# Experts' last weights read in place by register, a split last projection, and unread matmuls on TensorE in a two-block transformer kernel

**Profile.** The page is one execution under the profiler, slowest core; times in us unless marked ns, Lnnn a source line. Parts: engine busy times, 40 slices in busy tenths (PEclk is TensorE's granted clock), DMA queues, the critical chain, the costliest instruction groups (busy, mean ns, idle before and its releaser), DMA issues.

```text
span 1804.4 us, 39731 instructions
## 1 busy us (share of the span) xinstructions
PE 1603.7 (89%) x15479; PEld 628.7 (35%) x15479; DVE 1532.8 (85%) x1816; ACT 1344.7 (75%) x2636; POOL 419.1 (23%) x805
## 2 busy tenths in 40 slices
PE   6794989365598999999999999999999999999998
PEld 5453853254495222222222222222222222222224
DVE  4762637758845999999999999999999999999983
ACT  3112647315442698999999999999999999999995
POOL 3372027426300002223132021420111202101020
PEclk9896989757797799999999999999999999999999
DMA  7214121303031001011011010110101101101111
GB/s 247 62 53 129 56 60 52 116 10 86 15 56 39 4 6 29 15 30 31 13 30 24 12 24 6 25 22 8 23 9 21 25 5 25 18 12 24 30 30 42
DMA packets 89579, 68.66 MB, mean 38 GB/s; under 512 B 32176, under 2 KB 78032, under 8 KB 89392
## 3 DMA queue, kind: packets, MB, share of 16 engines
q1 hardware_dynamic: 77872, 48.00, 10.7%
q0 software_dynamic: 11520, 18.12, 4.8%
HBM read 25.20 MB, written 23.18 MB: 27 GB/s over the span
## 4 chain that ended last, share of the span: by engine, by line
DVE 56%; PE 6%; issue 4%; DMA 2%; SPq 1%; POOL 0%; ACT 0%; POOLq 0%; DVEq 0%
DVE at_tops L1730 55%; PE bank L1602 2%; PE bank L1618 2%; DMA at_shiftT<-at_shift 1%; DMA queries<-at_shiftT 1%; DVE at_neg L1723 1%; PE bank L1590 0%; SPq L1441 0%; PE bank L1638 0%; PE bank L1636 0%; PE bank L1639 0%; SPq L1350 0%; DVE inverses L1336 0%; PE bank L1647 0%; SPq L1454 0%
## 5 line engine op out<-in xcount | busy, mean ns | idle before, releaser
L1730 DVE TENSOR_REDUCE at_tops<-bank 128x1 f32<-128x1024 f32 x1024 | 1171.4, 1215 | 15.9 <-PE bank L1590 15.1
L1692 ACT ACTIVATE experts_then_probs<-bank 128x512 f32<-128x512 f32 x2048 | 1104.9, 599 | 102.9 <-PE bank L1602 83.0
L1590 PE MATMUL bank<-keys,queries 64*128 64x512 bf16 x2048 | 631.5, 389 | 26.6 <-DVE at_tops L1730 21.2
L1618 PE MATMUL bank<-experts_then_probs,values 128*32 128x256 f32 x8192 | 642.2, 391 | 0.0
L1602 PE MATMUL bank<-queries,keys 64*128 64x512 bf16 x2048 | 623.9, 383 | 5.9 <-DMA queries<-at_shiftT 5.9
L1618 PEld LDWEIGHTS bank<-experts_then_probs,values 128*32 128x32 f32 x8192 | 167.9, 108 | 413.2 <-ACT experts_then_probs L1692 341.0
L1602 PEld LDWEIGHTS bank<-queries,keys 64*128 64x128 bf16 x2048 | 123.0, 93 | 424.3 <-ACT experts_then_probs L1692 385.6
L1509 POOL CAST at_shift<-at_neg 128x8 bf16<-128x8 f32 x64 | 12.2, 191 | 921.7 <-DVE at_neg L1723 921.7
L1590 PEld LDWEIGHTS bank<-keys,queries 64*128 64x128 bf16 x2048 | 116.4, 94 | 74.3 <-DVE at_tops L1730 68.6
L870 POOL DMA_DIRECT2D keys<-operand_parts x168 | 86.7, 524 | 1.4 <-issue 1.3
L289 POOL DMA_INDIRECT sorted_pairs<-g_rows,pair_slot x64 | 62.0, 969 | 45.2 <-DVE pair_slot L534 26.0
(11 more groups left out here) (257 smaller groups left out, 1385.0 us busy)
## 6 DMA issues: line engine op xcount, KB each, us to landing
queries<-operand_parts SPq DMA_DIRECT2D x192, 32.0 KB
keys<-operand_parts POOLq DMA_DIRECT2D x168, 32.0 KB
sorted_pairs<-zeros SPq DMA_DIRECT2D x16, 288.0 KB, 3.3
xnT<-at_sumsT SPq DMA_DIRECT2D x240, 8.0 KB
ep_slots<-sorted_pairs SPq DMA_DIRECT2D x4, 768.0 KB, 7.9
made_of_pairs<-ep_slots SPq DMA_DIRECT2D x4, 768.0 KB, 3.7
queries<-at_shiftT SPq DMA_DIRECT2D x192, 2.0 KB
sorted_tokens<-zeros SPq DMA_DIRECT2D x8, 312.0 KB, 3.4
```

The lines of the kernel that those rows point to most:

```text
L1590: mm = nc.tensor.matmul(bank[:, unit_bank(u) + a % WIDE, :], queries[pair % 2][rows, at:at + P], keys[pair % 2][rows, kb * CHUNK:(kb + 1) ...
L1618: mm = nc.tensor.matmul(bank[32 * j:32 * j + 32, O_BANK, 0:HALF], values[pair % 2][:, kt, h, :], probs[:, s % PR, q * HALF:(q + 1) * HALF] ...
L1692: nc.scalar.activation(probs[:, s % PR, :], bank[:, bank_of(n, s), :], ACT.Exp).then_inc(p_ready, 1)
L1730: nc.vector.tensor_reduce(tops[:, m % 2, h * TPC + qt, kb // WIDE:kb // WIDE + 1], bank[:, at:at + WIDE, :].rearrange("p b n -> p (b n)"), ...
```

**Old kernel.**

| what | us |
|---|---|
| time, median of 3 (1802.75 to 1803.92) | 1802.87 |
| the profiled execution: its own time, its span | 1806.11, 1804.4 |
| PE busy, DVE busy, ACT busy in the span | 1603.7, 1532.8, 1344.7 |
| the maxima of the attention (L1730), 1024 instructions | 1171.4 |

**Computes.**

```python
xn = _layernorm(x, axis=-1)
s = _L0_attn_ref(xn, ...)                 # relu features, k^T v, division by the norm
g = _silu(_L0_ffn_ref(xn, ...))           # top 2 of 8: relu(xs @ W1[e] + b1[e]) @ W2[e] + b2[e], hidden 256
x = x + s * g
xn = _layernorm(x, axis=-1)
s = _L1_attn_ref(xn, ...)                 # softmax(q k^T) v over 2048 keys, then @ wo.T
g = _silu(_L1_ffn_ref(xn, ...))           # top 1 of 8: relu(x @ W1[e]) @ W2[e], hidden 512
x = x + s * g
```

**Change tried.** In both experts' stages the second product's weights are no longer copied: TensorE loads the expert's number into a register of its own and reads them where they lie (for that the first block's table has its biases ahead of the second weights). In the second stage DVE copies only the first weights, and waits for the hidden product that used the ring's place instead of the second product. Ahead of each norm's transposes TensorE runs 48 transposes into a bank that nothing reads. In the attention's last chunk scores are taken head by head for each key tile, the projection is split in two, the part of the first seven head pairs (`project_pairs`) and that of the last (`project_last`), and 20 unread transposes stand ahead of the last part.

```diff
@@ normalise, TensorE
+            for _ in range(UNREAD):          # UNREAD = 48
+                nc.tensor.transpose(bank[:, 7, 0:P], k.ident[:, :], k.ident[:, :])
             for g in range(GROUPS):
@@ sorted_pairs_of_experts
-        wt = sb("weights", [P, R, STRIDE0])
+        B1_AT, B2_AT, W2_AT = HIDDEN0, HIDDEN0 + HB, HIDDEN0 + HB + D
+        wt = sb("weights", [P, R, W2_AT])
...
+            def weights_of(j):
+                return pe.value_load(r0.weight_at[0:1, j:j + 1])
...
-                    mm = nc.tensor.matmul(bank[:, Y_BANK + u, 0:D], hT[:, u, i * P:(i + 1) * P], wt[:, u, W2_AT + i * D:W2_AT + (i + 1) * D],
+                    mm = nc.tensor.matmul(bank[:, Y_BANK + u, 0:D], hT[:, u, i * P:(i + 1) * P], WB[:, bass.ds(at + (W2_AT + i * D), D)],
...
             for j in range(SLOT_TILES0):
+                at = weights_of(j)
...
-                made(j)
+                made(j, at)
...
-                nc.vector.tensor_copy(wt[:, j % R, :], WB[:, bass.ds(at, STRIDE0)]).then_inc(w_ready, 1)
+                nc.vector.tensor_copy(wt[:, j % R, :], WB[:, bass.ds(at, W2_AT)]).then_inc(w_ready, 1)
@@ sorted_experts (TensorE as above, with W2[:, bass.ds(at + i * D, D)])
             for j in range(SLOT_TILES):
...
                 if j >= R:
-                    dve.wait_ge(y_ready, j - R + 1)
-                nc.vector.tensor_copy(w1[:, u, :], W1[:, bass.ds(at, r.hidden)]).then_inc(w1_ready, 1)
-                nc.vector.tensor_copy(w2[:, u, :], W2[:, bass.ds(at, HB * D)]).then_inc(w2_ready, 1)
+                    dve.wait_ge(h_ready, j - R + 1)
+                nc.vector.tensor_copy(w1[:, j % R, :], W1[:, bass.ds(ahead, r.hidden)]).then_inc(w1_ready, 1)
+                if j + 1 < SLOT_TILES:
+                    ahead = weights_of(j + 1)
@@ softmax_attention
-        keys_of = lambda s: s // G * 2 + s % 2
+        tile_of = lambda n, s: (s % 2, s // 2) if n == NCHUNKS - 1 else (head_of(s), s // G * 2 + s % 2)
...
-                pe.wait_ge(p_ready, n * S + G * g + 3 + half)
+                coupled = n == NCHUNKS - 1
+                pe.wait_ge(p_ready, n * S + G * g + (2 + 2 * half if coupled else 3 + half))
...
+            def project_pairs(c):
+                pe.wait_ge(k.attn_scaled, QC + c + 1)
+                pe.wait_ge(gated, QC)
+                if c:
+                    pe.wait_ge(last_scaled, c)
+                for t in range(TPC):
+                    at = (QC + c) * CHUNK + t * P
+                    nc.tensor.matmul(bank[:, project_bank(QC + c), t * P:(t + 1) * P], attnT[0:ROWS, at:at + P], w.woT[0:ROWS, :],
+                                     start=(t == 0), stop=False, skip_group_check=True)
+
+            def project_last(c):
+                pe.wait_ge(last_scaled, c + 1)
+                for t in range(TPC):
+                    mm = nc.tensor.matmul(bank[:, project_bank(QC + c), t * P:(t + 1) * P], last_rows[:, c, t % 2 * P:(t % 2 + 1) * P],
+                                          w.wo_last[:, t // 2, :], start=False, stop=True, skip_group_check=True)
+                mm.then_inc(projected, 1)
...
-            ending.update({(NCHUNKS - 1, 16 + 5 * c): (project, QC + c) for c in range(QC - 1)})
+            ending.update({(NCHUNKS - 1, 15 + 4 * c): (project_pairs, c) for c in range(QC)})
+            ending.update({(NCHUNKS - 1, 17 + 4 * c): (project_last, c) for c in range(QC - 1)})
...
             spread_sums(QC - 1)
-            project(2 * QC - 1)
+            for _ in range(20):
+                nc.tensor.transpose(bank[:, S_BANK + 1, 0:P], k.ident[:, :], k.ident[:, :])
+            project_last(QC - 1)
```

More of the change, by code:

```diff
@@ L132, in normalise @@
     x, xnT, bank = k.x, k.xnT, k.bank
+    UNREAD = 48
     with ExitStack() as ctx:
@@ L589, in sorted_pairs_of_experts @@
         group = lambda g: slots[:, FROM[g]:FROM[g + 1], :]
-        W2_AT, B1_AT, B2_AT = HIDDEN0, HIDDEN0 + HB * D, HIDDEN0 + HB * D + HB
         @block.sync
@@ L622, in hidden, with made @@
                 mm.then_inc(h_ready, 1)
-            def made(j):
+            def weights_of(j):
+                return pe.value_load(r0.weight_at[0:1, j:j + 1])
+            def made(j, at):
                 u = j % R
@@ L648, in weights_of @@
             def weights_of(j):
-                return dve.value_load(r0.weight_at[0:1, j:j + 1], min_val=0, max_val=(EXPERTS - 1) * STRIDE0)
+                return dve.value_load(r0.weight_at[0:1, j:j + 1])
             def fetch(j, at):
-                nc.vector.tensor_copy(wt[:, j % R, :], WB[:, bass.ds(at, STRIDE0)]).then_inc(w_ready, 1)
+                nc.vector.tensor_copy(wt[:, j % R, :], WB[:, bass.ds(at, W2_AT)]).then_inc(w_ready, 1)
             for j in range(R - 1):
@@ L1204, in sorted_experts @@
         w1 = sb("w1", [P, R, r.hidden])
-        w2 = sb("w2", [P, R, HB * D])
         hT = sb("hT", [P, R, HB * P])
-        (rows_cleared, rows_ready, x_turned, xT_out, w1_ready, w2_ready, h_ready, h_out, y_ready, y_out) = (
-            sem(n) for n in ("rows_cleared", "rows_ready", "x_turned", "xT_out", "w1_ready", "w2_ready", "h_ready", "h_out", "y_ready",
+        (rows_cleared, rows_ready, x_turned, xT_out, w1_ready, h_ready, h_out, y_ready, y_out) = (
+            sem(n) for n in ("rows_cleared", "rows_ready", "x_turned", "xT_out", "w1_ready", "h_ready", "h_out", "y_ready",
                              "y_out"))
@@ L1253, in hidden, with weights_of, made @@
                 mm.then_inc(h_ready, 1)
-            def made(j):
+            def weights_of(j):
+                return pe.value_load(r.weight_at[0:1, j:j + 1])
+            def made(j, at):
                 u = j % R
                 pe.wait_ge(h_out, j + 1)
-                pe.wait_ge(w2_ready, j + 1)
                 if j >= R:
@@ L1261, in made @@
                 for i in range(HB):
-                    mm = nc.tensor.matmul(bank[:, Y_BANK + u, 0:D], hT[:, u, i * P:(i + 1) * P], w2[:, u, i * D:(i + 1) * D],
+                    mm = nc.tensor.matmul(bank[:, Y_BANK + u, 0:D], hT[:, u, i * P:(i + 1) * P], W2[:, bass.ds(at + i * D, D)],
                                           start=(i == 0), stop=(i == HB - 1))
                 mm.then_inc(y_ready, 1)
+            pe.wait_ge(k.experts_in, 32)
             turn(0)
@@ L1290, in _, with weights_of @@
             dve.wait_ge(k.experts_in, 32)
+            def weights_of(j):
+                return dve.value_load(r.weight_at[0:1, j:j + 1])
+            ahead = weights_of(0)
             for j in range(SLOT_TILES):
-                u = j % R
-                at = dve.value_load(r.weight_at[0:1, j:j + 1], min_val=0, max_val=(EXPERTS - 1) * r.hidden)
                 if j >= R:
-                    dve.wait_ge(y_ready, j - R + 1)
-                nc.vector.tensor_copy(w1[:, u, :], W1[:, bass.ds(at, r.hidden)]).then_inc(w1_ready, 1)
-                nc.vector.tensor_copy(w2[:, u, :], W2[:, bass.ds(at, HB * D)]).then_inc(w2_ready, 1)
+                    dve.wait_ge(h_ready, j - R + 1)
+                nc.vector.tensor_copy(w1[:, j % R, :], W1[:, bass.ds(ahead, r.hidden)]).then_inc(w1_ready, 1)
+                if j + 1 < SLOT_TILES:
+                    ahead = weights_of(j + 1)
         @block.scalar
@@ L1599, in score @@
                 free_bank(n, s)
-                rows = head_rows(head_of(s))
-                at = keys_of(s) * P
+                h, kt = tile_of(n, s)
+                rows = head_rows(h)
+                at = kt * P
                 nc.tensor.matmul(bank[:, bank_of(n, s), :], keys[pair % 2][rows, at:at + P],
@@ L1616, in weigh @@
                     q, h = divmod(j, 2)
-                    s = G * g + 2 * h + half
+                    s = G * g + (2 * half + h if coupled else 2 * h + half)
                     mm = nc.tensor.matmul(bank[32 * j:32 * j + 32, O_BANK, 0:HALF], values[pair % 2][:, kt, h, :],
@@ L1624, in project @@
             def project(i):
-                c = i - QC
                 pe.wait_ge(k.attn_scaled, i + 1)
[L1627 to L1631, removed]
+                pe.wait_ge(m_out, NCHUNKS * UNITS)
                 for t in range(TPC):
                     at = i * CHUNK + t * P
[L1634 to L1640, removed]
+                    mm = nc.tensor.matmul(bank[:, project_bank(i), t * P:(t + 1) * P], attnT[:, at:at + P], w.woT[:, :], start=True, stop=True)
+                mm.then_inc(projected, 1)
[13 more added lines that the diff above has]
+                                          w.wo_last[:, t // 2, :], start=False, stop=True, skip_group_check=True)
                 mm.then_inc(projected, 1)
@@ L1852, in build @@
         blocks = hidden0 // P
-        w2_at, b1_at, b2_at = hidden0, hidden0 + blocks * D, hidden0 + blocks * D + blocks
+        b1_at, b2_at, w2_at = hidden0, hidden0 + blocks, hidden0 + blocks + D
         late_loads = [(of_expert[:, :, 0:hidden0], a["L0_ffn_W1"].rearrange("e d h -> d e h")),
```

(2 more changed lines are left out.)

**Outcome.** Change in run time: +2.1%.

The changed kernel takes 1842.16 us (median of 4, 1838.66 to 1843.19), the kernel before 1802.81 us; the ratio is 1.0214, with a 95% interval of 1.0197 to 1.0232. It is 39 us slower. The profiled execution took 1841.54 us with a span of 1839.8 us.

A forecast was written before the change was run, and what follows sets the result against it. DVE's maxima were taken to bound the attention, unchanged, with all the touched stretches on the path. Gains of 8 + 4 + 6 + 3 = 21 us gave a forecast of 1782 us, range 1770 to 1797.

The forecast's parts named there:

- The register work on TensorE, taken as mostly hidden behind queued matmuls: First experts' stage: TensorE must load a register per slot, taken as mostly hidden, with no cost in the sum.
- The strongest way to the other side: Both experts' stages: exposed register loads, 0.25 us at 72 + 39 slots, 28 us; about 1820 us; chance of slower 0.06.
- The gains, 21 us in all: Whole kernel: 8 us first experts' stage, 4 us second, 6 us layer norms and 3 us end, all less time.
- 8 us from the smaller copy in the first experts' stage: First experts' stage: with a 386-column copy, TensorE sets the pace, 1.03 instead of 1.15 us per slot; 8 us less.
- 4 us in the second experts' stage from half the copies and an earlier release: Start of the second experts' stage: TensorE's waits for slowed copies, 2.00 us at one slot, shrink; 4 us less.
- 6 us in the norms: Layer norms: full clock for gate products saves 6 us in the second, 4 in the first; 6 counted at two-thirds chance.
- 3 us at the end from the split projection and the unread transposes ahead of it: Last projection: half its products move ahead and the rest run at full clock; 3 us less.

**Why the prediction was wrong.**

The main cause, stated outright: in the changed kernel the address of every matmul of the second product was worked out and tested against its range on TensorE's sequencer, the part that issues its instructions, ahead of that matmul, twice per slot in the first experts' stage and four times in the second. With the register load that made about 0.77 and 1.18 us of sequencer work per slot, more than the stream of matmuls could hide. With the bounds of the value named at TensorE's load, which makes the test once per slot and changes nothing else in the kernel's text, the kernel takes 1800.81 us instead of 1842.16 us.

- **The register work on TensorE, taken as mostly hidden behind queued matmuls: wrong, and this step failed.** The forecast counted a load per slot and no arithmetic. The load does take long, 0.302 us, but 111 of them are still there in the kernel of 1800.81 us. What the forecast left out were the register instructions of each use, 0.22 to 0.23 us for every matmul of the second product. The first stage went from 85.8 to 109.3 us (first to last sum on DVE), the second from 76.3 to 93.3 us (first to last result kept by ACT). The Trainium skill, page "Advanced Engine Details and Errata", section "Sequencer and Instruction Queues", says that engine instructions are pushed into a queue and others can be read while a control instruction executes. The traces agree up to a point. Against a kernel that reads the second product's weights at a fixed place, with no register work on TensorE, the bounds at the load leave 0.655 us of such work per slot of the second stage, and the stage grew from 70.4 to 71.4 us only; about 0.53 us more per slot, without the bounds, made it 93.3 us. In the first stage 0.563 us of work lengthened the 72 slots from 88.0 to 94.1 us, 0.09 us each, and the next 0.21 us by 0.21 us each; but there, with the fixed place, TensorE's weight loads waited 12.3 us in all for DVE's copies, so not all of what was hidden need have been hidden behind matmuls.
- **The strongest way to the other side, a register load that stands exposed on TensorE at each slot: the right engine, not the whole of the work.** It put 28 us on the loads, at 0.25 us each where the trace shows 0.302 us, and came to about 1820 us. With all loads in place and one range test for each the loss was gone; it came when the arithmetic of each use was added. A kernel with that arithmetic and without the loads was not run.
- **The gains, 21 us in all: much too large by themselves.** With the fixed place, so with nothing of the register work, the kernel took 1799.74 us, 3.7 us less than the kernel before. The next four points say where the rest went.
- **8 us from the smaller copy in the first experts' stage: none.** Even with no register work on TensorE at all the stage took 88.0 us against 85.8 us. The copy fell from 0.50 to 0.36 us, but the gap between DVE's sum and the copy grew from 0.13 us, as in these lines of the kernel before, to 0.42 us:

```profile
174.53 0.29 DVE L666 TENSOR_TENSOR ep_slots<-bank,ep_weights 128x128 f32<-128x128 f32 x1 [0.22 <-PE bank L630]
...
174.95 0.50 DVE L652 COPY ep_weights<-WB 128x642 f32 x1
```

So from the sum's end to the copy's end it went from 0.63 to 0.78 us. Before the change DVE's load named bounds and so the range test stood behind the load (L649), where DVE waited anyway; without the bounds it stands ahead of the copy (L659). The sequencer's lines for it in the kernel before, and in the changed one:

```profile
L649 DVEq FUSED_REGOPS  x72: 190/190/203, 158.2 to 248.6; - x72
L649 DVEq SEQ_ASSERT  x72: 23/23/35, 158.5 to 248.8; - x72
```

```profile
L659 DVEq FUSED_REGOPS  x144: 46/118/203, 158.5 to 272.3; - x144
L659 DVEq SEQ_ASSERT  x72: 23/23/35, 158.7 to 272.2; - x72
L659 DVE COPY ep_weights<-WB x72: 360/362/366, 158.9 to 272.4; 128x386 f32 x72
```

That this gap is why the smaller copy brought nothing was not shown: with the bounds named at the loads of both engines it closed, but with TensorE's register work in place the stage took 94.1 us with and without it.

- **4 us in the second experts' stage from half the copies and an earlier release: the mechanism held, somewhat larger.** With TensorE's register work out of the way the stage takes 70.4 us instead of 76.3 us, and the waits of TensorE's weight loads for a copy of the first weights went from 5.5 to 0.7 us.
- **6 us in the norms, if the unread transposes bring the full clock and it holds over the short gaps: none.** In both traces 17.2 us pass from the start of the last centring to that of the last gate product of the second norm (362.3 to 379.5 us before, 386.6 to 403.8 us after). The unread transposes did bring the clock up, to 2.4 GHz in their second half, but it did not hold: behind them TensorE stood idle for 3.2 us, until the first group's transposes at 381.53 us, and from 381.7 us on to the norm's end the granted clock was 0.50 of the full one, with the gate products at 3.58 us as ever. The first gate product began at 384.96 us, so the narrow gate products did not bring the clock down here. The Trainium skill, "TensorE: Matmul & The Clock Gate", Part 1, says that the clock's default is the lower one and that activity releases it; the rise in the trace agrees. Whether without that pause the clock would have held through the gate products was not tried; TensorE was busy for 19.16 of the last 19.20 us at the lower clock.
- **3 us at the end from the split projection and the unread transposes ahead of it: held in the traces, not in the whole time.** From the last maximum to the end 51.7 us pass instead of 54.5 us. With the experts' stages put back the rest of the change brings no measurable gain (1806.16 against 1803.48 us, ratio 0.9993 to 1.0023). The attention's own length varied from 1176 to 1185 us between the traces; what took up the 2.8 us is not shown.

**What to carry to other kernels.**

An operand addressed by a register is not free where it is used: count the sequencer's instructions for each use, as the profile lists them under the engine's queue, against the time of the array's work in the same loop. A value's bounds belong to its load, so that the range test is made once, at a place of one's choosing; leaving out two arguments cost 41 us here on TensorE. And a shorter copy helps only if what stands ahead of it does not grow: 0.14 us less of copy saved nothing in a stage where the gap before the copy grew by 0.29 us.

**What the runs showed of the hardware.**

In these traces a register load from SBUF takes 0.30 us on DVE and on TensorE alike (medians of 0.300 to 0.309 us), and the range test 0.15 us on TensorE and 0.19 us on DVE where it stands behind the load, with an assertion of 18 to 23 ns. TensorE's stream of matmuls hid nearly all of 0.655 us of such work per slot of the second experts' stage (70.4 to 71.4 us for 39 slots), and nothing of the 0.53 us that came on top (93.3 us). A register load whose value was not used was missing from the trace, so the load could not be timed by leaving its user out.
